# A decoder layer with routed experts: expert numbers loaded into registers eight at a time, between the pieces of the third shared chunk

## The diff under test

The one list of 39 `value_load` on TensorE, which stood between the third shared chunk and the routed blocks, is taken out. A function `experts(g)` loads up to eight neighbouring numbers with one call and appends them to the same list. It is called five times, the first after `shared_gate(2, 2)` and the last after `shared_down(2, 2)`. It waits for `placed` at 1 (only `expert_of`) where the old code waited for 2, and it leaves out the run-time check of the bounds.

```diff
+WIDE = 8
...
+            expert = []
+
+            def experts(g):
+
+                pe.wait_ge(placed, 1)
+                b0, b1 = g * WIDE, min(NBLK, (g + 1) * WIDE)
+                _, numbers = nc.values_load_multi_w_load_instructions(
+                    expert_of[0:1, b0:b1], engines=[mybir.EngineType.PE], min_val=0, max_val=NE - 1,
+                    skip_runtime_bounds_check_because="the layout counts at most NE - 1 experts that end ahead of a block")
+                expert.extend(numbers)
...
             shared_gate(2, 2)
+            experts(0)
             shared_down(2, 0)
+            experts(1)
             shared_up(2, 2)
+            experts(2)
             shared_down(2, 1)
+            experts(3)
             shared_down(2, 2)
+            experts(4)
...
-            pe.wait_ge(placed, 2)
-            expert = [pe.value_load(expert_of[0:1, b:b + 1], min_val=0, max_val=NE - 1) for b in range(NBLK)]
```

## The program it belongs to

```python
sg = silu(x @ Wsg.T); su = x @ Wsu.T
shared_out = (sg * su) @ Wsd.T                       # 352 wide
scores = softmax(x @ Wr.T)
topk_scores, topk_idx = top_k(scores, 2)
w_full = sum(one_hot(topk_idx, 8) * topk_scores[..., None], axis=-2)
g = silu(einsum('bsd,efd->bsef', x, Wg)); u = einsum('bsd,efd->bsef', x, Wu)   # 176 wide
out_e = einsum('bsef,edf->bsed', g * u, Wd)
x = layernorm(x + einsum('bsed,bse->bsd', out_e, w_full) + shared_out)
```

## Baseline

| | |
|---|---|
| time, median of 3 runs | 964.91 us (963.01 to 966.88) |
| the profiled execution: time, span | 968.13 us, 966.2 us |
| TensorE matmul busy over the span | 845.6 us (88%) |
| VectorE, GpSimd, ScalarE busy | 698.5 us, 616.3 us, 459.5 us |
| granted TensorE clock, mean | 0.95 |

### Profiler output for the unedited kernel

One profiled execution on the slowest core, in us unless ns is written; L12 is line 12 of the kernel. 1 busy time (PEld: TensorE's weight loads), 2 busy tenths in 40 slices (PEclk: granted clock), 3 DMA queues, 4 the chain that ended last, 5 costly groups with the idle time before them and its releaser, 6 DMA issues. The chain is left out here.

```text
span 966.2 us, 17676 instructions
## 1 busy us (share of the span) xinstructions
PE 845.6 (88%) x5526; PEld 702.8 (73%) x5526; DVE 698.5 (72%) x1564; ACT 459.5 (48%) x1007; POOL 616.3 (64%) x781
## 2 busy tenths in 40 slices
PE   0668999999999999999999999997989897199981
PEld 0436888888888888888888888875847575199970
DVE  4976888888887887887887887873735765055556
ACT  2324545555555555554555545543534552056643
POOL 2557877888888878878878878870611774034433
PEclk9887999999999999999999999997988989599996
DMA  8452022022022022021021021522600122034444
GB/s 316 187 180 56 7 61 56 5 60 55 5 60 55 5 60 53 7 60 49 11 60 42 18 60 35 107 92 64 183 0 1 56 72 83 11 92 130 122 161 144
DMA packets 56939, 69.59 MB, mean 72 GB/s; under 512 B 5686, under 2 KB 51430, under 8 KB 56006
## 3 DMA queue, kind: packets, MB, share of 16 engines
q1 hardware_dynamic: 50342, 58.36, 21.4%
q0 software_dynamic: 3472, 9.35, 2.6%
q10 hardware_dynamic: 3088, 1.40, 0.5%
HBM read 37.61 MB, written 31.50 MB: 72 GB/s over the span
## 5 line engine op out<-in xcount | busy, mean ns | idle before, releaser
L619 PE MATMUL psum<-w_split,x_parts 128*128 128x512 f32 x1152 | 299.8, 405 | 4.9 <-PEq L195 4.4
L619 PEld LDWEIGHTS psum<-w_split,x_parts 128*128 128x128 f32 x1152 | 211.0, 192 | 44.4 <-issue 4.6
L871 POOL TENSOR_TENSOR arena<-arena,rot_s 128x256 f32<-128x256 f32 x128 | 157.7, 1252 | 71.3 <-issue 38.9
L747 ACT ACTIVATE arena<-arena 128x1024 f32<-128x1024 f32 x64 | 67.8, 1060 | 132.9 <-DVE arena L831 132.9
L882 POOL TENSOR_TENSOR stats<-stats 128x8 f32<-128x8 f32 x64 | 123.1, 1924 | 5.0
L886 POOL TENSOR_TENSOR arena<-arena,stats 128x1024 f32<-128x1024 f32 x64 | 122.2, 1909 | 5.0
L647 PE MATMUL psum<-wo,arena 128*128 128x256 f32 x512 | 123.0, 384 | 1.4 <-ACT arena L742 1.4
L647 PEld LDWEIGHTS psum<-wo,arena 128*128 128x128 f32 x512 | 93.4, 192 | 12.1 <-ACT arena L742 1.8
L727 ACT ACTIVATE arena<-psum 64x128 f32<-64x128 f32 x256 | 69.2, 270 | 68.7 <-PE psum L664 66.3
L2072 POOL DMA_INDIRECT y_rows<-arena x39 | 37.4, 959 | 82.0 <-ACT arena L1708 81.7
L836 DVE TENSOR_TENSOR arena<-arena,rot_c 128x1024 f32<-128x1024 f32 x64 | 78.4, 1225 | 8.5
(11 more groups left out here) (273 smaller groups left out, 1692.1 us busy)
## 6 DMA issues: line engine op xcount, KB each, us to landing
routed_rows<-wds_raw SPq DMA_DIRECT2D x17, 1032.0 KB, 7.3
arena<-routed_rows SPq DMA_DIRECT2D x39, 129.0 KB, 2.3
arena<-y_rows SPq DMA_DIRECT2D x8, 512.0 KB, 4.6
x<-in_x SPq DMA_DIRECT2D x1, 2048.0 KB, 7.8
arena<-in_Wq SPq DMA_DIRECT2D x1, 2048.0 KB, 15.1
wo<-in_Wo SPq DMA_DIRECT2D x1, 2048.0 KB, 23.2
arena<-in_Wlk SPq DMA_DIRECT2D x1, 2048.0 KB, 28.1
qk_bias<-in_Wlv SPq DMA_DIRECT2D x1, 2048.0 KB, 15.3
```

The lines of the kernel that those rows point to most:

```text
L619: last = nc.tensor.matmul(bank[:, :], xs[:, k, :], w_split[:, i, part, k, g * GW:(g + 1) * GW], start=n == 0, stop=n == 5)
L747: nc.scalar.activation(squares, qk_b, ACT.Square).then_inc(squared, 1)
L871: last = nc.gpsimd.tensor_tensor(halves(part[:, i]), halves(src[:, i, :, 0:ROT])[:, :, ::-1, :], mem["rot_s"][:, i, :].rearrange("p (a b) ...
```

## Expected

TensorE was taken to set the pace, standing still 23.65 us for register loads. At most 22 us gained, less 2 to 3 us for five batches, gave about 19.5 us: 964.9 - 19.5 = 945.4 us, predicted as 945.5, range 941.5 to 953.

## Timing with the edit

Faster: a run takes 2.5% less time than it did.

| | before | after |
|---|---|---|
| time, median | 965.89 us (963.01 to 968.84) | 940.14 us (938.81 to 942.01) |
| ratio of the runs, 95% interval | | 0.975 (0.972 to 0.978) |
| the profiled execution: time, span | 968.13 us, 966.2 us | 938.81 us, 936.9 us |
| TensorE matmul busy over the span | 845.6 us (88%) | 837.1 us (89%) |
| granted TensorE clock, mean | 0.95 | 0.968 |

The ratio makes 24.1 us of gain (965.89 x 0.025; by the interval 21.2 to 27.0); the medians themselves are 25.75 us apart.

A forecast was written before the change was run, and what follows sets the result against it.

The forecast's parts named there:

- the gap was the loads and that nothing else needed it: Between third shared chunk and routed blocks: TensorE's 23.65 us standstill is 39 register loads, 0.61 us each; nothing else needs it.
- VectorE would hold the first block: First routed block: its matmuls cannot start before VectorE's piece and splitting end, near 820 us; at most 22 us gained.
- the earlier start is carried to the end: Routed blocks: at 2.125 us each, slower than row loads about 1.05 us apart, they pass the earlier start on unshortened.
- the five batches would cost 2 to 3 us: Loads placed in the shared chunk: five batches, partly hidden, likeliest take 2 to 3 us off the gain.
- the 1.6 us that had been weighed: Per batch, if each register still costs about a third of a load; five cost 8 us, perhaps half showing.
- The rival: A batch is eight 0.61 us loads in sequence; all 23.65 us stay, about 965 us; within 0.5% given 0.05.

## Looking back

### Why the prediction was right in its sign and too small in its size

The main cause: TensorE had stood still for 23.65 us between the third shared chunk and the first routed block, working through 39 register loads of 0.653 us each (25.5 us, of which some 1.9 us ran beside the chunk's last matmuls), and that time is gone. The first block's matmuls now follow the chunk after 2.94 us instead of 25.40 us, 22.46 us sooner, and everything behind them moved forward with them. With the five loads of eight put back to the old place the kernel still took 940.88 us against 940.14 us for the change, so it is the shorter loop, and hardly the place of it, that made the kernel faster.

The forecast was 945.5 us, with a range of 941.5 to 953: at most 22 us of gain, less 2 to 3 us for the five batches of loads. Its steps:

- **That the gap was the loads and that nothing else needed it** was right. The prediction got a load of 0.61 us by dividing the gap by 39. The trace has the loads by their source line: a load of 0.301 us, a register operation of 0.146 us and an assertion of 0.018 us, every 0.653 us. The prediction never mentioned the test of the bounds. It is half of the matter: with single loads at the old place and only the test left out, the stop was 12.63 us (953.43 us in all); with loads of eight at the old place and the test kept, 13.39 us (954.25 us); with loads of eight there and no test, 1.97 us (940.88 us).
- **That VectorE would hold the first block** until about 3 us behind the shared chunk (near 820 us against 816.83 us) was right: it is 2.94 us, and VectorE's split that ends just ahead of it closes an unbroken row of VectorE's pieces that begins at the chunk's end.
- **That the earlier start is carried to the end**, because the blocks are slower than the loads of their rows, was right: the blocks go at 2.123 us each against 2.125 us before. The row loads had been read as 1.05 us apart; eight of them in 8.39 us, the last taking 0.34 us, start 1.15 us apart, which is still faster than a block.
- **That the five batches would cost 2 to 3 us** is the step that failed. They took 0.59 to 1.07 us each, nearer to the one latency (0.61 us) than to the 1.6 us that had been weighed, so the price per batch was about right, but none of it lies on the path: the loads ran ahead of the matmuls, the first one began at 800.9 us with matmuls that stand ahead of it running until 803.57 us, and the wait ahead of the last shared piece stayed 0.85 us. Even with all five in a row behind the last piece the first block started only 3.47 us behind the chunk, since the first of the five began some 2 us ahead of the chunk's end (810.5 against 812.57 us) and VectorE was busy with its own pieces until 814.97 us anyway.
- **What the sum left out** is TensorE's clock behind the gap. The granted clock, in stretches from the first transpose on (start:end, length, busy time and instructions, clock, DMA share, GB/s), before and then after:

```profile
840.48:848.28 7.80, 7.13 (x26) 0.50 0.00 0
848.28:852.00 3.72, 3.72 (x30) 1.00 0.04 8
```

```profile
812.29:818.33 6.04, 5.01 (x23) 0.72 0.45 123
818.33:830.00 11.67, 11.67 (x88) 1.00 0.38 99
```

After 23.65 us of standing still the first 7.8 us of the blocks ran at 0.50, the lower of the two levels (1.2 of 2.4 GHz); after 1.05 us the first 6 us ran at 0.72. From the first block's matmuls to the last block's transfer start it took 87.2 us before (842.23 to 929.43) and 85.9 us now (814.19 to 900.13), 1.26 us less. The traces of all six kernels go together in this. These are the 6 us from the first block's matmuls on before, after, and with single untested loads at the old place:

```profile
842.23:848.23 6.00, 6.00 (x22) 0.50 0.00 0
```

```profile
814.19:820.19 6.00, 6.00 (x31) 0.72 0.42 109
```

```profile
827.55:833.55 6.00, 6.00 (x32) 0.73 0.00 0
```

Where these 6 us ran at 0.72 or 0.73 (the change, the eight untested loads put back, the single untested ones), the blocks took 85.8 to 85.9 us; where they ran at 0.50 to 0.53 (before, the eight tested loads at the old place, the single tested ones between the pieces), 87.0 to 87.2 us. The length of the stop alone does not decide it: behind the 12.63 us of the single untested loads it was 0.73, behind the 13.39 us of the eight tested ones 0.53. No run changed the clock by itself, so that it is the cause is read from these pairs. The 1.26 us come on top: 22.46 + 1.26 = 23.7 us, against 24.1 us (21.2 to 27.0) by the measured ratio.

So the forecast of 945.5 us (19.5 us of gain) against a median of 940.14 us is short by the 2.5 us for the batches, which cost nothing, by the 1.3 us of clock, and by half a microsecond of rounding. The remaining 1.1 us of the 5.4 us are within the spread of the runs (938.81 to 942.01 us). The median lies 1.4 us under the low end of the range. The rival, that a batch is eight loads of 0.61 us in a row, did not hold: a load of eight takes 0.60 to 0.66 us in the median, some twice a single one (0.30 us).

### What to carry to other kernels

A wait that the profile puts down to "issue" can be a list of instructions that are not counted as busy: look them up by their source line and count what each number really costs, the test of its bounds included, before pricing the fix. Where many small integers are read into registers, one load for eight of them and a proof in place of the run-time test each took away nearly half of the stop here (10.3 and 11.0 of 23.65 us), and together 21.7 us of it. Once the loop was short its place hardly mattered, and while it was long, spreading it hid only a part (7.5 us of gain).

### What the runs showed of the hardware that was not expected

A load of one register took 0.301 us and one of eight 0.60 us, so by these two each further register costs about 0.04 us. The Trainium skill (Runtime: NRT & Kernel Launch, Instruction fetch mechanics) gives about 0.2 us a register, also in bulk, for the loads that the runtime itself puts in, which by the same page come from HBM; as an estimate by that, a load of eight would take 1.6 us. The numbers here lie in on-chip memory, and the measurement decides for them. The test of one number, 0.28 to 0.305 us with its share of the queue's own time, costs about as much as the load of it.

The longest of the five loads, 1.07 us in all three kernels that load eight at a time, is the last one, which loads only seven numbers. After the change it is:

```profile
L1401 PEldq TENSOR_LOAD <-arena x1: 1072/1072/1072, 809.3 to 809.3; - x1
```

Why a load of seven takes longer than one of eight was not tried.

The stretch from the first gate matmul of the retention stage (line 1338 before, 1339 after) to the end of the third shared chunk takes either about 104.5 or 101.1 us in the five kernels that have no single loads inside it: 712.3 to 816.83 us before, 710.1 to 811.25 us after; with loads of eight at the old place 104.6 us untested (708.0 to 812.57) and 101.1 us tested (712.1 to 813.22), with single untested loads there 104.5 us (708.7 to 813.16), though none of these three has a load in it ahead of its last 2.1 us. The granted clock between 785 and 795 us goes with it (start:end, length, busy, clock, DMA share, GB/s), for before, after, eight untested, eight tested and single untested:

```profile
785.00:795.00 10.00, 9.12 (x34) 0.66 0.28 95
```

```profile
785.00:795.00 10.00, 8.84 (x52) 1.00 0.24 82
```

```profile
785.00:795.00 10.00, 8.78 (x41) 0.78 0.19 68
```

```profile
785.00:795.00 10.00, 8.33 (x53) 1.00 0.29 101
```

```profile
785.00:795.00 10.00, 8.74 (x39) 0.76 0.19 67
```

The clock fell there in three of these traces and not in two, and the shorter stretches are those in which it didn't. With one trace of each kernel it is not shown whether a kernel always does the same. This is 3.4 us of the 5.6 us by which the two profiled executions differ ahead of the change; the other 2.2 us were already there when the stretch began (712.3 against 710.1 us). What decides whether the clock falls there was not tried.
